# Second graph layer: double PSUM banks, normalisation split between ScalarE and VectorE, row statistics by bn_aggr and a power on GpSimd

**Profile.** How to read it: one execution, slowest core, us unless ns; L and a number is a source line. 1 busy time by engine, 2 the same in 40 slices (tenths; PEclk the granted TensorE clock), 3 DMA queues, 4 the chain that set the end, 5 groups by cost and what they waited for, 6 DMA issues and landing times. The chain is left out here.

```text
span 863.8 us, 12631 instructions
## 1 busy us (share of the span) xinstructions
PE 766.4 (89%) x4589; PEld 645.2 (75%) x4589; DVE 539.2 (62%) x1304; ACT 447.7 (52%) x784; POOL 237.7 (28%) x459
## 2 busy tenths in 40 slices
PE   2999988999999998588695899979699999999994
PEld 2899766889998887455233777879589999999893
DVE  4466697777777677699586778678422434333333
ACT  1233886666666565355583677245544344443431
POOL 1023363221110010766004676133202121211212
PEclk9999999999999999699896999989899999999998
DMA  4321700000000000000000000000000000000001
GB/s 153 98 74 38 223 0 1 1 0 2 1 1 1 0 1 1 0 1 1 1 0 1 1 1 2 1 1 2 1 1 1 25 14 25 13 25 19 19 25 38
DMA packets 14653, 17.54 MB, mean 20 GB/s; under 512 B 1152, under 2 KB 10112, under 8 KB 14464
## 3 DMA queue, kind: packets, MB, share of 16 engines
q1 hardware_dynamic: 14592, 16.74, 6.4%
HBM read 12.54 MB, written 4.19 MB: 19 GB/s over the span
## 5 line engine op out<-in xcount | busy, mean ns | idle before, releaser
L686 ACT ACTIVATE gates<-ps,lbias 128x512 f32<-128x512 f32 (+1 forms) x252 | 146.1, 638 | 19.5 <-PE ps L111 13.6
L628 POOL TENSOR_TENSOR H<-hf,H 128x512 fp32r<-128x512 f32 (+1 forms) x36 | 55.3, 1537 | 205.2 <-DVE H L706 205.2
L109 PE MATMUL ps<-H,lstm 128*128 128x512 f32 (+1 forms) x252 | 94.8, 376 | 7.5 <-ACT gates L686 5.3
L111 PE MATMUL ps<-H,lstm 128*128 128x512 f32 (+1 forms) x252 | 93.8, 372 | 0.0
L1408 ACT ACTIVATE f_h<-ps 128x512 f32<-128x512 f32 x96 | 57.5, 599 | 69.7 <-PE ps L111 66.2
L110 PE MATMUL ps<-H,lstm 128*128 128x512 f32 (+1 forms) x252 | 93.5, 371 | 0.0
L699 DVE TENSOR_TENSOR hf<-gates,tanc 128x512 f32<-128x512 f32 (+1 forms) x72 | 59.9, 832 | 38.8 <-ACT tanc L675 31.1
L130 DVE TENSOR_TENSOR f_a<-ps,f_a 128x512 fp32r<-128x512 f32 x32 | 22.1, 692 | 94.7 <-ACT f_a L123 94.7
L675 ACT ACTIVATE tanc<-cell 128x512 f32<-128x512 f32 (+1 forms) x72 | 42.1, 585 | 59.0 <-DVE cell L732 55.6
L109 PEld LDWEIGHTS ps<-H,lstm 128*128 128x128 f32 x252 | 48.2, 191 | 18.9 <-ACT gates L686 6.5
L1364 PE MATMUL ps<-whole,f_h 128*128 128x128 f32 x512 | 59.9, 275 | 0.7 <-ACT f_h L1408 0.7
(11 more groups left out here) (228 smaller groups left out, 1868.6 us busy)
## 6 DMA issues: line engine op xcount, KB each, us to landing
xt<-in_xt SPq DMA_DIRECT2D x16, 256.0 KB, 2.7
out<-f_res SPq DMA_DIRECT2D x16, 256.0 KB, 2.3
lraw<-in_lstm_w SPq DMA_DIRECT2D x1, 2048.0 KB, 9.3
late_raw<-in_late_w SPq DMA_DIRECT2D x1, 768.0 KB, 4.3
whole<-in_whole_w SPq DMA_DIRECT2D x1, 576.0 KB, 4.2
gnn<-in_gnn_w SPq DMA_DIRECT2D x1, 192.0 KB, 2.3
row_i<-in_src SPq DMA_DIRECT2D x1, 128.0 KB, 3.5
row_i<-in_dst SPq DMA_DIRECT2D x1, 128.0 KB, 3.7
```

Of the source, the lines that this page charges most:

```text
L109: nc.tensor.matmul(out, wh, xh, start=start, stop=False)
L111: return nc.tensor.matmul(out, wl, xh, start=False, stop=stop)
L628: nc.gpsimd.tensor_tensor(lo_, cols(c, hf[:, c.q, 0:c.n]), f32(hi_), ALU.subtract).then_inc(H_done, 1)
L686: nc.scalar.activation(gates[:, c.q, g, 0:c.n], ps[:, 4 * c.q + g, 0:c.n], ACT.Tanh if g == 2 else ACT.Sigmoid, bias=m.lbias[:, col:col + ...
```

**Starting point.**

| what | value |
|---|---|
| time, median of 3 | 865.84 us |
| the profiled execution's own time | 865.93 us |
| its span | 863.8 us |
| mean granted TensorE clock | 0.959 |
| busy in the span: PE, DVE, ACT, POOL | 766.4, 539.2, 447.7, 237.7 us |
| 350 to 362 us (first block fills): PE, DVE, ACT, POOL busy; clock | 7.00, 7.78, 2.48, 9.41 us; 0.50 |
| 362 to 418 us (first block runs): PE, DVE, ACT, POOL busy; clock | 48.52, 53.02, 31.98, 33.82 us; 1.00 |
| 425 to 458 us (second block): PE, DVE, ACT busy; clock | 30.75, 22.39, 24.10 us; 0.92 |
| both coefficient pairs of the first block | 420.77 to 424.39 us |
| coefficients of the second block | 458.79 to 460.58 us |
| ReLU on ScalarE in the second block, from pair to pair of 1.52 us | 1.785 us |
| normalising a 128x128 tile on ScalarE elsewhere in the kernel (L1193) | 26.0 us for 64 |

**Reference program.**

```python
x = _layernorm(x + _L0_gnn_ref(x, adj, ...))          # rows normalised over their 128 features
# second layer, inside x + _L1_gnn_ref(x, adj, ...)
agg = jnp.einsum('nm,bmd->bnd', A_hat, features)
x = agg.reshape(-1, d)
h = jax.nn.relu(_batchnorm(x @ W1.T + b1, g1, be1))   # 256 channels, statistics over all 8192 rows
out = h @ W2.T + b2
out = _batchnorm(out, g2, be2)                        # 128 channels
```

**Change tried.** The turned sum and the aggregation get two PSUM banks each. The row mean and variance come from bn_aggr on VectorE, 1/sqrt from an add and a power on GpSimd (before: GpSimd combined the raw statistics, ScalarE took the root, VectorE the reciprocal). Of the four 128x128 tiles of a group, ScalarE normalises three and VectorE one. Channel counts are split and placed around the row statistics. The two coefficient sets of the first block are computed together, and all roots of coefficients become a power on GpSimd. In the second block each product waits for its own half of the ReLU, and the count of a group follows the store of the next. The depth falls by one slot on ScalarE and TensorE. The diff's core:

```diff
-def batch_coef(nc, v, act_wait, chain, stats, gamma, beta, scale, shift, tmp, rec_sem, root_sem):
-
-    chain(nc.vector.bn_aggr(tmp[:, 0:2], stats))
-    chain(nc.vector.tensor_scalar(tmp[:, 2:3], tmp[:, 1:2], EPS_NORM, None, ALU.add))
-    nc.vector.reciprocal(tmp[:, 3:4], tmp[:, 2:3]).then_inc(rec_sem, 1)
-    v.wait_ge(root_sem, act_wait)
-    chain(nc.vector.tensor_tensor(scale, gamma, tmp[:, 4:5], ALU.mult))
-    chain(nc.vector.tensor_tensor(tmp[:, 5:6], tmp[:, 0:1], scale, ALU.mult))
-    chain(nc.vector.tensor_tensor(shift, beta, tmp[:, 5:6], ALU.subtract))
+def batch_coef(nc, v, pool_root, chain, stats, gamma, beta, scale, shift, mv, tmp, spread):
+
+    for t, s in enumerate(stats):
+        last = chain(nc.vector.bn_aggr(mv[:, t, :], s), wait=t == len(stats) - 1)
+    nc.vector.tensor_scalar(tmp[:, 0, :], mv[:, :, 1], EPS_NORM, None, ALU.add).then_inc(spread, 1)
+    v.wait_ge(pool_root, 1)
+    chain(nc.vector.tensor_tensor(scale, gamma, tmp[:, 1, :], ALU.mult))
+    chain(nc.vector.tensor_tensor(tmp[:, 2, :], mv[:, :, 0], scale, ALU.mult))
+    chain(nc.vector.tensor_tensor(shift, beta, tmp[:, 2, :], ALU.subtract))
...
+        ON_ACT = GB - 1
+        TURN, AGG = (1, 6), (0, 7)
...
             @block.gpsimd
             def _(pool):
-                nc.gpsimd.memset(eps[:, :], EPS_NORM).then_inc(made, 1)
+                nc.gpsimd.memset(power[:, :], -0.5).then_inc(made, 1)
+                pool.wait_ge(made, 1)
                 def slot(i, parity):
                     if live(i, 0):
-                        hold(pool, turned, i - 1, passed)
+                        wait(pool, turned, i - 1)
                         nc.gpsimd.tensor_tensor(hsum[:, parity, :], f32(H[:, HI, i, :]), f32(H[:, LO, i, :]),
                                                 ALU.add).then_inc(summed, 1)
                     if live(i, 2):
-                        hold(pool, counted, i - 1, passed)
-                        hold(pool, normed, i - 3, passed)
-                        group_stats(nc, pool, S, ln[:, parity, :, :], i - 2, halves, passed)
+                        root_rows(nc, pool, mv, power, i - 2, gathered, guarded, ready)
                 slots(DEPTH, slot)
+                pool.wait_ge(spread, 1)
+                nc.gpsimd.tensor_tensor(tmp[:, 1, :], tmp[:, 0, :], power[:, 0:2], ALU.pow).then_inc(root, 1)
             @block.vector
             def _(v):
-                def slot(i, parity):
-                    u = (parity + 1) % 2
+                def judge(g, t):
+                    v.wait_ge(kept, 2 * g + t + 1)
+                    nc.vector.bn_stats(st1[:, t, g, :], pre1[:, t, g, :]).then_inc(judged, 1)
+                def slot(i, parity):
+                    if live(i, 3):
+                        g = i - 3
+                        c = slice(g * GB, (g + 1) * GB)
+                        v.wait_ge(ready, g + 1)
+                        nc.vector.scalar_tensor_tensor(out=below[:, c], in0=mv[:, c, 0], scalar=-1.0, in1=mv[:, c, 1],
+                                                       op0=ALU.mult, op1=ALU.mult).then_inc(shifted, 1)
+                        for b in range(ON_ACT, GB):
+                            x, n = group4(X[:, g, :])[b], g * GB + b
+                            nc.vector.tensor_scalar(x, x, mv[:, n, 0:1], mv[:, n, 1:2], ALU.subtract,
+                                                    ALU.mult).then_inc(normed_v, 1)
                     if live(i, 2):
-                        v.wait_ge(turned, i - 1)
-                        add_and_count(nc, v, X, ps[:, 1, :], stats, i - 2, added, counted)
-                    if live(i, 3):
-                        v.wait_ge(rooted, i - 2)
-                        nc.vector.reciprocal(ln[:, u, 3, :], ln[:, u, 3, :]).then_inc(ready, 1)
-                        v.wait_ge(ready, i - 2)
-                        for b, x in enumerate(group4(X[:, i - 3, :])):
-                            last = nc.vector.tensor_scalar(x, x, ln[:, u, 0, b:b + 1], ln[:, u, 3, b:b + 1],
-                                                           ALU.subtract, ALU.mult)
-                        last.then_inc(normed, 1)
+                        g = i - 2
+                        v.wait_ge(turned, g + 1)
+                        nc.vector.tensor_tensor(X[:, g, :], ps[:, TURN[g % 2], :], X[:, g, :], ALU.add).then_inc(added, 1)
                     if live(i, 5):
-                        for t in range(2):
-                            v.wait_ge(kept, 2 * (i - 5) + t + 1)
-                            nc.vector.bn_stats(st1[:, t, i - 5, :], pre1[:, t, i - 5, :]).then_inc(judged, 1)
+                        judge(i - 5, 0)
+                    if live(i, 2):
+                        v.wait_ge(added, g + 1)
+                        for b, x in enumerate(group4(X[:, g, :])):
+                            last = nc.vector.bn_stats(stats[:, g * GB + b, :], x)
+                        last.then_inc(counted, 1)
+                        gather_rows(nc, v, mv, stats, g, counted, gathered)
+                    if live(i, 5):
+                        judge(i - 5, 1)
                 slots(DEPTH, slot)
                 v.wait_ge(judged, 2 * NG)
-                chain = Chain(v, chs)
-                for t in range(2):
-                    batch_coef(nc, v, t + 1, chain, st1[:, t, :, :].rearrange("p g s -> p (g s)"),
-                               m.vec[:, V_G1 + t:V_G1 + t + 1], m.vec[:, V_BE1 + t:V_BE1 + t + 1],
-                               m.bn1[:, 0, t:t + 1], m.bn1[:, 1, t:t + 1], tmp[:, t, :], rec, root)
+                batch_coef(nc, v, root, Chain(v, chs), [st1[:, t, :, :].rearrange("p g s -> p (g s)") for t in range(2)],
+                           m.vec[:, V_G1:V_G1 + 2], m.vec[:, V_BE1:V_BE1 + 2], m.bn1[:, 0, :], m.bn1[:, 1, :], mv1, tmp, spread)
             @block.scalar
             def _(act):
-                act.wait_ge(made, 1)
-                def slot(i, parity):
-                    u = (parity + 1) % 2
+                def slot(i, parity):
                     if live(i, 4):
-                        wait(act, wide, 2 * (i - 5))
-                        act.wait_ge(agged, i - 3)
-                        nc.scalar.activation(agg[:, parity, :], ps[:, 0, :], ACT.Copy).then_inc(copied, 1)
-                    if live(i, 5):
+                        g = i - 4
+                        act.wait_ge(agged, g + 1)
+                        wait(act, wide, 2 * (g - 1))
+                        nc.scalar.activation(agg[:, g % 2, :], ps[:, AGG[g % 2], :], ACT.Copy).then_inc(copied, 1)
+                    if live(i, 3):
+                        g = i - 3
+                        act.wait_ge(shifted, g + 1)
+                        for b in range(ON_ACT):
+                            x, n = group4(X[:, g, :])[b], g * GB + b
+                            last = nc.scalar.activation(x, x, ACT.Identity, bias=below[:, n:n + 1], scale=mv[:, n, 1:2])
+                        last.then_inc(normed, 1)
+                    if live(i, 4):
+                        g = i - 4
                         for t in range(2):
-                            act.wait_ge(wide, 2 * (i - 5) + t + 1)
-                            nc.scalar.activation(pre1[:, t, i - 5, :], ps[:, 2 * u + 2 + t, :], ACT.Identity,
+                            act.wait_ge(wide, 2 * g + t + 1)
+                            nc.scalar.activation(pre1[:, t, g, :], ps[:, 2 * (g % 2) + 2 + t, :], ACT.Identity,
                                                  bias=m.vec[:, V_B1 + t:V_B1 + t + 1]).then_inc(kept, 1)
-                    if live(i, 2):
-                        act.wait_ge(halves[3], i - 1)
-                        nc.scalar.activation(ln[:, parity, 3, :], ln[:, parity, 2, :], ACT.Sqrt, bias=eps[:, 0:1],
-                                             scale=1.0 / D).then_inc(rooted, 1)
-                slots(DEPTH, slot)
-                for t in range(2):
-                    act.wait_ge(rec, t + 1)
-                    nc.scalar.activation(tmp[:, t, 4:5], tmp[:, t, 3:4], ACT.Sqrt).then_inc(root, 1)
+                slots(DEPTH - 1, slot)
             @block.tensor
             def _(pe):
                 def slot(i, parity):
-                    u = (parity + 1) % 2
+                    if live(i, 1):
+                        g = i - 1
+                        pe.wait_ge(summed, g + 1)
+                        wait(pe, added, g - 1)
+                        for b, o in enumerate(group4(ps[:, TURN[g % 2], :])):
+                            last = nc.tensor.transpose(o, hsum[:, g % 2, b::GB], m.ident[:, :])
+                        last.then_inc(turned, 1)
                     if live(i, 4):
-                        pe.wait_ge(normed, i - 3)
-                        wait(pe, copied, i - 4)
-                        mm_each(nc, ps[:, 0, :], X[:, i - 4, :], m.ahat[:, :]).then_inc(agged, 1)
-                    if live(i, 5):
-                        pe.wait_ge(copied, i - 4)
-                        wait(pe, kept, 2 * (i - 6))
```

(99 more changed lines are left out.)

**After the run.** Slower: a run takes 1.9% more time than it did.

The changed kernel takes 883.06 us (median; 881.30 to 884.03) against 866.11 us for the kernel before in the same comparison: ratio 1.0194, 95% interval 1.0171 to 1.0217. The profiled executions have spans of 880.7 and 863.8 us.

The account below looks back on a forecast made before the run. The prediction took a new loop through GpSimd's power, about 4.65 us a slot against 3.92, to bound the first block. It summed 865.84 + 9.9 - 0.7 = 875.0 us, range 869 to 882.

Parts of the forecast that it names:

- VectorE's own work falls to about 3.6 us a slot: First block's slots: VectorE sheds three normalisations and the reciprocal, gains four bn_aggr and one small operation; 3.92 to 3.6 us.
- The counter-case: First block: power reaches VectorE well under 1.05 us or stall hidden; slot 3.6, kernel near 860 us; chance of faster 0.07.
- VectorE will wait for the power at the head of each slot: First block: each slot begins waiting for GpSimd's power of rows gathered near the end of the slot before.
- the loop: First block: small operation, normalisation, add, count, statistics, gather to power end, hand-over; about 4.65 us a slot, 0.73 above 3.92.
- The chain over GpSimd: First block, part of the loop: from gather start to power end, 1.92 us.
- +9.9: First block: its counts end near 430.6 instead of 420.74 us, 9.9 us later.
- The small operation takes 0.20 us: First block's slots: the one small operation added on VectorE was priced at 0.20 us, also within the loop.
- The first block's tail adds 6.9 us: End of first block: after the last power, normalising, aggregating, copying, the wide product and its count add 6.9 us.
- Coefficients and second block -0.7 us: Joint coefficients and second block: small terms -0.4 - 0.8 - 0.96 + 0.65 + 0.8 sum to -0.7 us.
- A lower granted clock may add: TensorE, at the start: sparser work might get a lower granted clock (0.50 from 350 to 362 us); no size given.

**Why the prediction was wrong.**

The direction was right, and the cause that was forecast is there but makes the smaller part of the loss: +9.2 us were forecast and about +17 measured, above the stated range (869 to 882). The main cause of the measured outcome is a collision that the prediction didn't have. VectorE's small operation with two inputs in SBUF (128x4, negated mean times inverse deviation) took 1.22 us for 0.16 in 13 of 16 groups, since GpSimd's 1.26 us sum of two 128x512 tiles had begun 0.06 us ahead of it. With only that sum held back until VectorE had passed, the kernel took 869.3 us instead of 883.1: 13.7 us, of some 17 lost.

Step by step:

- **VectorE's own work falls to about 3.6 us a slot: right in direction, a little too high.** The terms given for it sum to 3.92 - 0.78 - 0.20 + 0.38 + 0.20 = 3.52, and 3.38 us are measured, the slot with the sum held back less its wait (4.28 - 0.90). The counter-case, about 860 us if the wait were hidden, was right in size by luck. With normalising one slot later VectorE no longer waited for the power, the slot was 3.57 us and the kernel took 861.35 us, 4 us less than before. But there a round between TensorE and ScalarE sets the slot, 3.56 us also where VectorE stands idle 2.0 us ahead of a count; the prediction didn't have this limit.
- **VectorE will wait for the power at the head of each slot: right, its size too large.** It was idle 0.90 us there in each full slot (1.5 us in the first three groups, while the block fills). But the loop was put at 4.65 us, and without the collision it is 4.26 to 4.29 us. From the start of the add to the start of the count behind it are 0.60 us, not 0.71. From the start of the small operation to the next are 0.08, not 0.20. The chain over GpSimd, from the start of the gather to the end of the power, took 1.82 us, not 1.92. Over 15 slots that is 5.5 us too much: with the sum held back the first block took 76.1 us for 71.7 before, +4.4 where +9.9 stood.
- **The small operation takes 0.20 us: the step that failed.** It was priced as if VectorE were alone. 13 x 1.06 = 13.8 us were missing, more than the over-estimate of the loop took back: 9.9 - 5.5 + 13.8 = 18.2 us for the first block, where +18.1 were measured. The wait itself set this up: VectorE and the sum both start when the power ends. With normalising one slot later they met in the first three groups only, and the wait was gone too.
- **The first block's tail adds 6.9 us: right,** 439.93 - 433.10 = 6.83 us.
- **Coefficients and second block -0.7 us: right in sign, -2.3 in the traces.** The power is cheaper on fewer elements, 0.70 us for two columns and 0.55 for one, where 1.05, that of four, had been taken. A kernel with all of this and the old slots took 864.85 us, from 1.4 us less to 0.4 us more than before, so at most part of it shows in the time.
- **A lower granted clock may add: not seen.** It was 0.50 from 350 to 362 us before and after, and full from 362 to 424 us, though TensorE was busy only 43.3 of these 62 us.

The trace of the kernel before held the cue, at the end of the first layer:

```profile
342.41 0.69 DVE L723 TENSOR_TENSOR ig<-gates 128x512 f32<-128x512 f32 x1
342.49 1.73 POOL L628 TENSOR_TENSOR H<-hf,H 128x512 fp32r<-128x512 f32 x1 [28.93 <-DVE H L706]
343.03 1.74 DVE L729 TENSOR_TENSOR fc<-gates,cell 128x512 f32<-128x512 f32 x1
...
347.43 1.26 POOL L628 TENSOR_TENSOR H<-hf,H 128x512 fp32r<-128x512 f32 x1 [3.20 <-DVE H L706]
...
385.44 1.28 POOL L824 TENSOR_TENSOR c_hsum<-H 128x512 f32<-128x512 f32 x1
```

L723 and L729 do the same kind of product on tiles of one size, one in 0.69 us, the other in 1.74 beside a GpSimd operation; and that one, which began after L723, itself took 1.73 us where the same line takes 1.26 with VectorE idle. The add of the first block has one input in PSUM; it started at 385.42 us, beside the sum (L824), and took 0.67 us. The Trainium skill, page "SBUF — State Buffer", section "Who interferes with whom", states this as a rule: a VectorE instruction with two SBUF inputs contends with a GpSimd instruction that reads SBUF, and the later one blocks; one with at most one SBUF input, outside the two-port modes, does not. The traces agree in these cases: 1.22 us for 0.16 with two SBUF inputs behind the sum, 0.67 and 0.68 us with one input in PSUM beside it.

**What to carry to other kernels.**

Trace each new wait round its loop: an engine that waits at the head of its slot for what it asked for near the end of the last one pays the whole detour each slot; here one more slot of distance turned +17 us into -4. When two engines are released by the same event, look at what each does first: where the two contend, they meet slot after slot, here in 13 of 16 groups. When one engine stops waiting, look for the next round that sets the slot, here TensorE's and ScalarE's 3.56 us. Time a small VectorE operation with two SBUF inputs by what GpSimd does then, and read a long busy time of a tiny operation as waiting.

**What was not expected of the hardware.**

- Splitting GpSimd's sum did not help: the small operation was let through between the halves (0.68 us), and then the tensor_scalar of one SBUF tile was held by the second (0.82 us for 0.33). The kernel took 883.08 us, as with the sum whole. The Trainium skill, page "SBUF — State Buffer", section "Who interferes with whom", says of tensor_scalar that it can enter a two-port mode and then contends; the trace shows the stretch, not the mode.
- The power on GpSimd did not hold VectorE: in the kernel that normalises a slot later, the small operation began 0.09 us into a power of 1.04 us and took 0.14 us, in 12 groups alike. The Trainium skill, page "SBUF — State Buffer", section "SBUF: two separate sides", says that whoever starts first keeps the shared ports for its whole instruction. For this power, of four elements a partition, the measured row differs from that, if the span of the power in the profile is the instruction's.
- The cost of the power depends on its few elements: 0.55, 0.70 and 1.04 us for one, two and four a partition.
